# Edge sort with loads in setup and fused passes, second relation tables by 32-row products, expert outputs in two banks

**Trace summary.** How to read it: one execution, slowest core, us unless ns; L and a number is a source line. 1 busy time by engine, 2 the same in 40 slices (tenths; PEclk the granted TensorE clock), 3 DMA queues, 4 the chain that set the end, 5 groups by cost and what they waited for, 6 DMA issues and landing times. The chain is left out here.

```text
span 6834.1 us, 73057 instructions
## 1 busy us (share of the span) xinstructions
PE 4860.9 (71%) x21195; PEld 3438.6 (50%) x21195; DVE 4395.9 (64%) x7280; ACT 2061.1 (30%) x3710; POOL 1497.8 (22%) x1491
## 2 busy tenths in 40 slices
PE   0110288888888588889779769749945777665989
PEld 0000155544444466668667648648843333334877
DVE  5995499947999422232398362301138999997956
ACT  0000011122111233322233223212216777774332
POOL 0677677704666000001000000030020000000010
PEclk9999999999999799989889889879977888887989
DMA  1232143554435100014332002246543444442410
GB/s 29 113 137 88 46 128 112 105 209 171 121 107 103 50 9 9 9 44 121 104 134 70 14 19 67 86 146 181 181 116 132 156 154 155 156 135 91 133 41 19
DMA packets 375950, 683.76 MB, mean 100 GB/s; under 512 B 90742, under 2 KB 302768, under 8 KB 368017
## 3 DMA queue, kind: packets, MB, share of 16 engines
q1 hardware_dynamic: 300352, 523.14, 23.2%
q0 software_dynamic: 75344, 157.40, 8.8%
HBM read 507.64 MB, written 172.62 MB: 100 GB/s over the span
## 5 line engine op out<-in xcount | busy, mean ns | idle before, releaser
L812 PE MATMUL ps<-sum_hot_cell,sum_hot_src 128*128 128x500 bf16 x2640 | 706.8, 376 | 393.5 <-DVE sum_hot_src L756 391.2
L734 POOL DMA_INDIRECT sum_rows_in<-rel_table,rel_row x880 | 851.1, 967 | 317.7 <-issue 219.1
L758 DVE TENSOR_SCALAR sum_hot_cell<-x_nodes 128x1500 bf16<-128x1500 f16 (+1 forms) x880 | 891.3, 1013 | 0.0
L1937 PE MATMUL ps<-att_ring,acc 125*65 125x500 f32 x1000 | 602.7, 689 | 307.1 <-DVE att_ring L1758 307.1
L1875 ACT ACTIVATE att_ring<-att_ring,att_src 125x625 f32<-125x625 f32 x750 | 555.9, 808 | 256.6 <-DVE att_ring L1733 157.6
L812 PEld LDWEIGHTS ps<-sum_hot_cell,sum_hot_src 128*128 128x128 bf16 x2640 | 257.4, 98 | 673.0 <-issue 482.9
L1945 PE MATMUL ps<-acc,att_ring 125*125 125x257 f32 x2500 | 557.6, 386 | 41.0 <-DVE att_ring L1758 40.9
L817 PE MATMUL ps<-sum_rows_in,sum_hot 128*128 128x256 f32 x1760 | 548.1, 393 | 0.0
L1945 PEld LDWEIGHTS ps<-acc,att_ring 125*125 125x125 f32 x2500 | 475.8, 191 | 120.2 <-DVE att_ring L1758 45.4
L1699 DVE CUSTOM_DVE_ANT_0 att_masks<-att_masks,aux 125x3125 bf16<-125x3125 bf16 x150 | 510.4, 3409 | 31.5 <-ACT aux L1821 19.5
L1758 DVE SCALAR_TENSOR_TENSOR att_ring<-att_ring,att_cell 125x3125 f32<-125x3125 f32 (+1 forms) x162 | 511.8, 3165 | 1.6 <-ACT att_ring L1875 1.3
(11 more groups left out here) (468 smaller groups left out, 8431.2 us busy)
## 6 DMA issues: line engine op xcount, KB each, us to landing
att_cell<-cells SPq DMA_DIRECT2D x150, 781.2 KB, 4.5
att_masks<-masks SPq DMA_DIRECT2D x150, 762.9 KB
rel_table<-rel_stage SPq DMA_DIRECT2D x50, 2048.0 KB, 6.4
ffn_w<-in_L_ffn_W SPq DMA_DIRECT2D x64, 1024.0 KB, 7.4
sum_cell<-cells SPq DMA_DIRECT2D x125, 156.2 KB, 4.2
sage_cell<-cells SPq DMA_DIRECT2D x125, 156.2 KB, 2.2
masks<-sum_stage POOLq DMA_DIRECT2D x25, 762.9 KB, 11.8
sum_rows_in<-rel_table,rel_row POOLq DMA_INDIRECT x880, 2.8
```

Of the source, the lines that this page charges most:

```text
L734: pool.indirect_dma_start(rows_in[:, b, u, :], None, table, bass.IndirectOffsetOnAxis(rows[:, k:k + 1], 0)).then_inc(gathered[b], 16)
L758: dve.tensor_scalar(hot_cell[:, b, u, :], K.columns[:, :, 0:CW], K.cell[:, k], None, ALU.is_equal).then_inc(s_hot, 1)
L812: pe.matmul(K.ps[:, bass.ds(side * 4 + j, 1), 0:BW].rearrange("p a n -> p (a n)"), hot_src[:, b, u, :], hot_cell[:, b, u, j * BW:(j + 1) * ...
L1937: pe.matmul(K.ps[0:W, side, 0:BAND], node_rows[s][0:NPT, h, :], ring[0:NPT, b % RB, v, 0:BAND], start=s == 0, stop=s == NT - 1).then_inc(s ...
```

**Timings so far.**

| what | value |
|---|---|
| time, median of 3 | 6841.74 us (6837.75 to 6843.27) |
| the profiled execution's time / its span | 6835.82 / 6834.1 us |
| granted TensorE clock, mean | 0.922 |
| busy: TensorE, VectorE, ScalarE, GpSimd | 4860.9, 4395.9, 2061.1, 1497.8 us |
| first fill of an edge tile (VectorE L251) starts | 25.76 us |
| first instruction of the first-tables stage on ScalarE | 204.07 us |
| last copy of the first tables' loop output (L662) | 587.63 us |
| first zeroing of the first edge sum (L765) | 787.59 us |
| second tables: first product / one tile | 1403.63 us / 7.95 us |
| experts: first and last output addition (L1491) | 2351.5, 2953.7 us |
| one step (5 tiles of one expert) | 14.77 us |

**Task.**

```python
# first graph layer (relational), 16 edge types, 128 blocks of 2x2, run twice (w1, then w2)
xs  = x[src].reshape(e, 128, 2)
msg = einsum('ebi,ebio->ebo', xs, w[etype]).reshape(e, 256) * norm
out = segment_sum(msg, dst) + bias + x @ loop_w
# first feed-forward layer: 8 experts, every expert on every node, gated by a softmax over 8
h   = relu(bn(x @ W1[e] + b1[e]));  h = relu(bn(h @ W2[e] + b2[e]))
x  += gate[:, e] * (h @ Wo[e] + bo[e])
```

**Patch.** Edge inputs: they are filled and loaded in `setup`, dst and edge type from SyncE's queue, src and weight from ScalarE's, each as rows 0:112, 112:127 and the last row; x is loaded in the sorting stage instead, after GpSimd has cleared rows 96 and up. Sorting keeps the marks of all 25 buckets in SBUF, scans each bucket into PSUM, copies the scan into the rank under the mark, lets ScalarE copy the totals, and adds the offsets in one pass per bucket. The `tile_of` loop moves to VectorE's end of `first_tables`. The second tables' products take 32 rows (features) against a 32x(16x32) block, each into one of six banks, ScalarE and VectorE copying out every other one. The experts' outputs go to two banks (2 and 3) and TensorE waits from the third output on.

```diff
@@ class EdgeInput, new
+        self.s_filled = [... nc.semaphore(f"filled{i}")) for i in range(4)]
...
+    def fill(self, dve):
+        for i, value in enumerate((N, 0, 0, 0.0)):
+            dve.memset(self.tiles[i][:, :], value).then_inc(self.s_filled[i], 1)
+    def load(self, eng, which):
+        for i in which:
...
+            eng.wait_ge(self.s_filled[i], 1)
+            eng.dma_start(self.tiles[i][0:FULL, :], whole[0:FULL]).then_inc(self.s_loaded[i], 16)
+            eng.dma_start(self.tiles[i][FULL:P - 1, :], whole[FULL:P - 1]).then_inc(self.s_loaded[i], 16)
+            eng.dma_start(self.tiles[i][P - 1:P, 0:TAIL], last).then_inc(self.s_loaded[i], 16)
@@ setup
+            pool.memset(K.x[96:P, :, :], 0.0).then_inc(K.x_cleared, 1)
-            dve.memset(K.x[:, :, :], 0.0).then_inc(zeroed, 1)
+            edges.fill(dve)
-            sp.dma_start(K.x[0:112, :, :], x_rows[0:112]).then_inc(loaded, 16)
-            sp.dma_start(K.x[112:NPT, :, :], x_rows[112:NPT]).then_inc(loaded, 16)
-            sp.wait_ge(loaded, 32)
+            edges.load(sp, (0, 2))
+        @block.scalar
+        def _(act):
+            edges.load(act, (1, 3))
@@ sort_edges
+        def scan(t):
+            return K.ps[:, 2 + t % 3, 0:EC]
+            for t in range(NT):
+                act.wait_ge(s_pick, t + 1)
+                act.copy(rowtot[:, t:t + 1], scan(t)[:, EC - 1:EC]).then_inc(s_total, 1)
-            with dve.Fori(0, NT // UN) as i:
-                turn = LoopChain(dve, lstep, i, 4 * UN + 1)
...
+            def mark(t):
+                dve.tensor_scalar(mine[:, t, :], bkt[:, :], bnum[:, t:t + 1], None, ALU.is_equal).then_inc(s_mine, 1)
+            def count(t):
+                dve.wait_ge(s_mine, t + 1)
+                if t >= 3:
+                    dve.wait_ge(s_total, t - 2)
+                dve.tensor_tensor_scan(scan(t), one[:, :], mine[:, t, :], 0.0, ALU.mult, ALU.add).then_inc(s_scan, 1)
+            def pick(t):
+                dve.wait_ge(s_scan, t + 1)
+                if t > 0:
+                    dve.wait_ge(s_pick, t)
+                dve.copy_predicated(rank[:, :], mine[:, t, :].bitcast(U32), scan(t)).then_inc(s_pick, 1)
+            mark(0)
+            mark(1)
+            count(0)
+            for t in range(NT):
+                if t + 2 < NT:
+                    mark(t + 2)
+                if t + 1 < NT:
+                    count(t + 1)
+                pick(t)
...
-            with dve.Fori(0, NT // UN) as i:
-                turn = LoopChain(dve, lstep2, i, 2 * UN)
-                turn.all([dve.tensor_scalar(mine[:, u, :], bkt[:, :], bnum[:, bass.ds(i * UN + u, 1)],
-                                            offs[:, bass.ds(i * UN + u, 1)], ALU.is_equal, ALU.mult) for u in range(UN)])
-                for u in range(UN):
-                    turn(dve.tensor_tensor(rank[:, :], rank[:, :], mine[:, u, :], ALU.add))
-                turn.end()
+            for t in range(NT):
+                if t > 0:
+                    dve.wait_ge(s_rank, t)
+                dve.scalar_tensor_tensor(out=rank[:, :], in0=mine[:, t, :], scalar=offs[:, t:t + 1], in1=rank[:, :],
+                                         op0=ALU.mult, op1=ALU.add).then_inc(s_rank, 1)
...
-            with dve.Fori(0, NT - 1) as b:
-                hold(dve, step, link.n + b)
-                dve.scalar_tensor_tensor(out=dt[:, :], in0=kt[:, :], scalar=ends[:, bass.ds(b, 1)], in1=dt[:, :],
-                                         op0=ALU.is_ge, op1=ALU.add).then_inc(step, 1)
@@ relation_tables
+    QR = 32
+    QUADS = P // QR
+    JOBS, BANKS, HALF = DC * QUADS, 6, DC * QUADS // 2
-        diag = ph.sb("diag", [P, DC, R, P])
+        blocks = ph.sb("blocks", [P, DC, R, QR])
+        def place(j):
+            return j // QUADS, slice(j % QUADS * QR, (j % QUADS + 1) * QR)
+        def bank(n):
+            return K.ps[:, 2 + n % BANKS, :]
+        def made(u, j):
+            c, f = place(j)
+            return stage[:, u, :, c, f]
-                    dve.tensor_copy(stage[:, u, p * 4:p * 4 + 4, 1, :], by_bank(t * PAIRS + p, 1)).then_inc(ev_dve, 1)
+                for j in range(1, JOBS, 2):
+                    n = t * JOBS + j
+                    dve.wait_ge(s_mm, n + 1)
+                    dve.tensor_copy(made(u, j), bank(n).rearrange("p (r f) -> p r f", f=QR)).then_inc(ev_dve, 1)
+                for j in range(0, JOBS, 2):
...
+                    act.copy(made(u, j), bank(n).rearrange("p (r f) -> p r f", f=QR)).then_inc(ev_act, 1)
-                    for c in range(DC):
-                        mm = pe.matmul(bank(n, c), xt[:, t % UN, c, :],
-                                       diag[:, c, p * 4:p * 4 + 4, :].rearrange("p r f -> p (r f)"), start=True, stop=True)
+                for j in range(JOBS):
+                    n = t * JOBS + j
+                    c, f = place(j)
+                    if n >= BANKS:
+                        pe.wait_ge(ev_act if (n - BANKS) % 2 == 0 else ev_dve, (n - BANKS) // 2 + 1)
+                    pe.matmul(bank(n), xt[f, t % UN, c, :], blocks[f, c, :, :].rearrange("p r f -> p (r f)"),
+                              start=True, stop=True, tile_position=(f.start, 0)).then_inc(s_mm, 1)
@@ dense_experts
-        ps_out = [K.ps[:, 2, 0:D], K.ps[:, 3, 0:D], K.ps[:, 0, 0:D], K.ps[:, 1, 0:D]]
+        ps_out = [K.ps[:, 2, 0:D], K.ps[:, 3, 0:D]]
-                            hold(pe, s_bias, m + (2 if h == 1 else 1))
+                            if h == 1:
+                                ahead(pe, s_bias, m)
-                            if u == 4:
-                                hold(pe, s_bias, m + 3)
+                            if u >= 2:
+                                ahead(pe, s_bias, m + u - 1)
```

More of the change, by code:

```diff
@@ L41 @@
 LN_EPS = 1e-5
+FULL = 112
+TAIL = E - (P - 1) * EC
 assert (E + NT * (PAIR * P - 1)) // (PAIR * P) * PAIR <= KT and NG % RING == 0 and NT % UN == 0
@@ L152, in floor125, with __init__, setup @@
     chain(v.tensor_tensor(q, q, tmp, ALU.add))
-def setup(K):
+class EdgeInput:
+    NAMES = ("dst", "src", "edge_type_16", "edge_weight1")
+    def __init__(self, K, scope):
+        nc = K.nc
+        self.K = K
+        self.s_filled = [Net.ctx.enter_context(nc.semaphore(f"filled{i}")) for i in range(4)]
+        self.s_loaded = [Net.ctx.enter_context(nc.semaphore(f"edges_in{i}")) for i in range(4)]
+        self.dst_i, self.src_i, self.et_i, self.w = self.tiles = [
+            scope.enter_context(nc.sbuf_tensor(f"edges_{n}", [P, EC], F32 if n == "edge_weight1" else I32)) for n in self.NAMES]
+    def fill(self, dve):
[3 more added lines that the diff above has]
+        for i in which:
+            v = self.K.inp[self.NAMES[i]]
+            v = v.rearrange("e o -> (e o)") if len(v.shape) == 2 else v
+            whole = v[0:(P - 1) * EC].rearrange("(p j) -> p j", j=EC)
+            last = v[(P - 1) * EC:E].rearrange("(p j) -> p j", p=1)
+            eng.wait_ge(self.s_filled[i], 1)
+            eng.dma_start(self.tiles[i][0:FULL, :], whole[0:FULL]).then_inc(self.s_loaded[i], 16)
+            eng.dma_start(self.tiles[i][FULL:P - 1, :], whole[FULL:P - 1]).then_inc(self.s_loaded[i], 16)
+            eng.dma_start(self.tiles[i][P - 1:P, 0:TAIL], last).then_inc(self.s_loaded[i], 16)
+def setup(K, edges):
     nc = K.nc
     with Phase(nc, "setup") as ph:
-        loaded, iota_done, consts = ph.sem("loaded"), ph.sem("iota_done"), ph.sem("consts")
-        zeroed = ph.sem("zeroed")
+        iota_done, consts = ph.sem("iota_done"), ph.sem("consts")
         irow = ph.sb("irow", [P, P], I32)
@@ L187, in _, with sort_edges @@
         def _(sp):
-            x_rows = K.inp["x"].rearrange("(t p) d -> p t d", p=NPT)
-            sp.wait_ge(zeroed, 1)
-            sp.dma_start(K.x[0:112, :, :], x_rows[0:112]).then_inc(loaded, 16)
-            sp.dma_start(K.x[112:NPT, :, :], x_rows[112:NPT]).then_inc(loaded, 16)
-            sp.wait_ge(loaded, 32)
-def sort_edges(K, rec, addr):
+            edges.load(sp, (0, 2))
+        @block.scalar
+        def _(act):
+            edges.load(act, (1, 3))
+def sort_edges(K, edges, rec, addr):
     nc = K.nc
     with Phase(nc, "sort") as ph:
-        loaded, filled, defaults = ph.sem("loaded"), ph.sem("filled"), ph.sem("defaults")
+        defaulted, defaults = ph.sem("defaulted"), ph.sem("defaults")
         step, sums, iota_done = ph.sem("step"), ph.sem("sums"), ph.sem("iota_done")
-        lstep, lstep2 = ph.sem("lstep"), ph.sem("lstep2")
-        placed = ph.sem("placed")
-        dst_i, src_i, et_i, ti = (ph.sb(n, [P, EC], I32) for n in ("dst_i", "src_i", "et_i", "ti"))
+        s_one, s_mine, s_scan, s_pick, s_place, s_rank = (ph.sem(n) for n in ("one", "mine", "scan", "pick", "place", "rank"))
+        s_total = ph.sem("total")
+        ti = ph.sb("ti", [P, EC], I32)
         dst, src, bkt, rank, tmp, tmp2, one = (
             ph.sb(n, [P, EC]) for n in ("dst", "src", "bkt", "rank", "tmp", "tmp2", "one"))
[L207 to L210, removed]
```

(148 more changed lines are left out.)

59 lines of the change are left out of this document (19 added, 40 removed).

**Effect.** The edit saved 2.6% of the run time.

The changed kernel takes 6668.92 us (median of 8, 6665.85 to 6678.71) against 6843.8 us before (median of 8, 6837.75 to 6859.48): a ratio of 0.9743, 95% interval 0.9733 to 0.9754, or 175 us less. The forecast was 6648 us with 6612 to 6708 as its range.

A forecast was written before the change was run, and what follows sets the result against it. The prediction took the kernel as a chain of stages, each bounded by its slowest engine. Sorting 100, second tables 74 and experts 20 us sum to 194 us saved, so 6648 us, 8 in 10 between 6612 and 6708.

The forecast's parts named there:

- the shorter way to the first edge scatter: Sorting stage: earlier loads, cheaper bucket passes, the moved tile_of loop and less waiting around the source rows, together minus 100 us.
- The loads: Sorting: edge loads issued in setup on two queues bring the first mark from 75.92 to about 32, minus 44 us.
- The passes over the buckets: Sorting, 25 tiles: mark, scan and predicated copy 48 instead of 66 us, minus 18; offsets 15 instead of 30.6, minus 15.
- The tile_of loop: Moved from sorting to behind the table products, hidden because the scatters end that stage: minus 22 us.
- The second tables: Second tables' stage: 32-row products overlapping partly give minus 71 us, smaller masks minus 3.
- about 5.1 us a tile: Second tables: TensorE's products about 3.9 us for 6.9, VectorE 4.5 us a tile; 5.1 instead of 7.95 us.
- A second step: Second tables: neighbouring fp32 products over 32 rows overlap only partly, about 3.9 us for 6.9.
- The experts: Expert steps: outputs in banks 2 and 3 only let the first half start 0.5 us earlier, 40 steps, minus 20 us.
- The forecast's slow end: No product overlap plus eviction waits (60 us), scan and copy at twice their price (35), expert stalls (60), loads late: 6860 us.

**Why the prediction was right, and where it was off.**

The main cause of the 175 us is the shorter way to the first edge scatter: the first-tables stage begins at 89 us instead of 204, and it is ended by 392 indirect DMAs in a row that take 564 us before and 563 us after, so its whole lead of 115 us passes on (117 at the first edge sum). The forecast had argued this and priced it at 100.

**The loads (forecast 44 us, measured about 53) are the term of the sort that was most mis-sized.** The first mark of a bucket moved from 75.9 to 16.0 us, 60 us; about 7 of these are the preparation of the source rows, which moved from ahead of the marks to behind them. In the trace before, SyncE was held 7 to 8 us at each of three arrays, at a DMA share of 0.07 and 24 GB/s, about one engine of sixteen. Moving the loads to `setup` does not cure that; splitting them does. In 112 and 15 rows, each issue holds its queue for 0.2 to 0.7 us and the arrays move at 100 GB/s while setup runs. With the loads left in setup but put back to 127 rows in one transfer, the first mark came at 35.1 us, near the 32 us that the forecast had: it priced the move and not the split. The Trainium skill states the rule on its page "DMA: Bandwidth & Descriptors", section "Why a DMA increments its semaphore by 16 and not by 1": the number of engines is the largest up to 16 that divides the slowest dimension on both sides of the transfer, and 127 partitions give 1. The trace agrees, by its share of 0.07.

**The passes over the buckets (forecast 18 us for the marks and 15 for the offsets) were right in kind and somewhat low for the marks.** The 25 buckets take 42.5 us instead of 65.9, so 23 us less: a bucket costs 1.69 us where the forecast had 1.9. The offsets take 16.5 instead of 30.6 us, 14 less. With both passes put back as before, and the loads left as changed, the table stage began 38.6 us later and the kernel took 6721.3 us, 52 more.

**The tile_of loop (forecast 22 us, hidden behind the scatters) was right.** It took 23 us of the sort before. Now it ends at 518 us beside scatters that last until 653. Put back in the sort it cost 18.5 us of stage and 15.5 us of kernel. Beside most of it a scatter takes 1.42 us from start to start instead of 1.27, about 1.5 us in all, which the forecast had at nothing.

**The second tables (forecast 74 us, measured 36) are the miss.** The step that failed is "about 5.1 us a tile", made of TensorE's and VectorE's busy times as if the two ran side by side. They do not, because the changed code puts the loop product (`x @ loop_w`), with one bank that VectorE empties last, ahead of the tile's products. TensorE waits 1.21 us of each round for that copy, VectorE 1.63 us for the first products, and the round is 5.67 us at the full clock. The granted clock then falls to 1.2 GHz again and again, to 0.82 in the mean where it was 1.00 before, and a tile takes 6.72 us on average. Worked out from these, about 14 of the 38 us missing are the round (24 times 5.67 less 5.1) and about 25 the lower clock (24 times 6.72 less 5.67).

With TensorE's order alone changed back (the loop product last, the next tile's transposes among the products) a tile took 4.42 us at a clock of 1.00, which is VectorE's 4.5 us as forecast. The stores then filled the DMA engines at 425 GB/s and ended after the last copy. The stage was 77 us shorter than before, where the forecast had 74, and the kernel took 6627.1 us: 42 us that the change left.

A second step was off in the other direction. The forecast put the 16 records of a tile's products, 6.9 us one after the other, at 3.9 us, a factor of 1.8. The 0.43 us for a record is right from start to start (eight of them in 3.43 us before); the 598 ns of the group's row is the length of one. In the kernel with the loop product last eight such records were followed by the loop product 1.28 us after they began (1332.90 to 1334.18): 2.7 times faster. The page "TensorE: Matmul & The Clock Gate" of the Trainium skill, section "Why this matters for your kernels", gives 3.07 for four products over 32 rows with 512 columns. The trace, in fp32, is somewhat below.

**The experts (forecast 20 us, measured 20 in the traces, 16 by undoing them) were right.** With banks 0 and 1 left free TensorE starts the first half without waiting for the fourth bias addition. That saves 1.57 us a step, and the outputs in two banks take 1.05 us longer, so 0.52 us are left where the forecast had 0.5. The outputs' additions span 582.4 instead of 602.2 us.

The misses, 17 us too few in the sort and 38 too many in the tables, offset each other in part, which is luck; the total lay 21 us from the forecast. With the tables' miss alone it would have been 38. The forecast's slow end is also not the sum of its own terms: 60, 35 and 60 us and loads that gain nothing (44) make 6847 us, not 6860.

After the experts the profiled pair gives back 8 us in unchanged code. The last 37 us of the kernel after have a granted clock of 0.85 where the last 34 of before have 0.96, which is 3 us of it; the medians, 175 us apart, do not show such a loss, and it was not followed further.

**What to carry to other kernels.**

The larger of two engines' busy times is a pipeline's pace only if neither waits for the other's last step: look for the one buffer that is written first and emptied last in a tile, and put its product at the end. A transfer of 127 rows in one piece looks like a slow memory; a DMA share near one sixteenth says that it is the number of engines. Work moved beside a stage's slowest engine is free only up to that engine's end, so read that end first: here 135 us were left. Then look whether it slows its neighbour.

**What the runs showed of the hardware.**

- Two queues' 127-row transfers share the rate of about one DMA engine: the share stays at 0.07 and 24 to 25 GB/s whether one queue issues (before) or two (the loads in setup, put back to 127 rows).
- The granted clock of the second tables was 0.82 in the mean, going between 1.2 and 2.4 GHz, where TensorE waited 1.21 us in each tile for VectorE. It stayed at 1.00 in the same stage with the same products in another order and a wait of 0.57 us in each tile.
- Four fp32 products over 32 rows each, eight records of 512 columns, took 1.28 us until the next product started, against 3.43 us for eight records over 128 rows (before).
- A scatter of one column takes 1.27 us from start to start on GpSimd once VectorE has stopped, 1.42 us beside VectorE's tile_of loop with the DMA share at 0.02 to 0.06, and about 1.47 us beside the making of the tables (68 in 100 us). With VectorE stopped and a store running (share 0.83) it was 1.27 us as well (the kernel with the loop back in the sort).
- The predicated copy of 392 elements from PSUM takes 0.58 us and the scan into PSUM 0.97 us, against 0.95 us for the scan into SBUF.
- Stores of 2 MB tiles ran at about 425 GB/s with the DMA share at 1.0. In the kernel with the loop product last they already end the stage: 25 tiles of 2.1 MB at this rate are about 123 us by estimate, while VectorE's copies take 109.
